# K splits of two batches and two mask sums moved to GpSimd in the last attention; four weight folds in the state space stage

## The edit

In the first expert stage only units 0 to 5 (batches 0 and 1) are split and only the masks of batches 0 and 1 are summed; `RESTS` goes from 6 buffers to 3. Units 6 to 11 are split by GpSimd alone, in four steps each, between the copies of V at the head of the last attention, and GpSimd then sums the masks of batches 2 and 3. SyncE waits for the 24 steps before it lays out `k_x` of batch 1, whose place holds the fp32 K of batches 2 and 3, and then lays out `k_y` of batch 2. All four pairs of folds are made in the state space stage, from four buffers.

```diff
-    HIDES = {0: 0, 1: 1, 3: 2, 5: 3}
-    HIGHS = ((0, 1, 2), (3, 4), (5, 6), (7, 8), (9, 10), (11,), (), ())
+    HIDES = {0: 0, 1: 1}
+    HIGHS = ((0, 1), (2,), (3,), (4,), (5,), (), (), ())
     MIDDLES = ((), (), *HIGHS[:6])
...
-                for u in range(UNITS):
+                for u in range(keys.ALONE):
                     keys.lowest(pool, u)
...
-                laid.ends_x(pool)
+                laid.end_x(pool, 0)
...
-    RESTS = 6
+    RESTS = 3
+    ALONE = 6
...
+    def alone(self, pool, u, step):
+        nc, (b, at) = self.nc, self.third(u)
+        if step == 0:
+            nc.gpsimd.tensor_copy(self.hi[:, b, at], self.k_f(u)).then_inc(self.k_alone, 1)
+        pool.wait_ge(self.k_alone, 4 * (u - self.ALONE) + step + (step == 0))
+        if step == 1:
+            nc.gpsimd.tensor_tensor(self.rest_alone[:, :], self.k_f(u), self.hi[:, b, at], ALU.subtract)\
+                .then_inc(self.k_alone, 1)
+        elif step == 2:
+            nc.gpsimd.tensor_copy(self.mid[:, b, at], self.rest_alone[:, :]).then_inc(self.k_alone, 1)
+        elif step == 3:
+            nc.gpsimd.tensor_tensor(self.low[:, b, at], self.rest_alone[:, :], self.mid[:, b, at], ALU.subtract)\
+                .then_inc(self.k_alone, 1)
+
+    def hide_alone(self, pool, b):
+        self.nc.gpsimd.tensor_tensor(self.hidden[:, b, :], self.hidden[:, b, :], self.attn_mask[:, :], ALU.add)\
+            .then_inc(self.hid_alone, 1)
...
-        FOLDS, SKIP = (12, 13), 14
+        FOLDS, SKIP = (11, 12, 13, 14), 15
...
-                    else:
-                        pe.wait_ge(keys.fold_read, 4)
...
-                    if i + LEAD == 4:
-                        keys.fold(pe, 2, back_ps)
-                    elif i + LEAD == 8:
-                        keys.fold(pe, 3, shift_ps)
...
     def third(self, sp):
+        sp.wait_ge(self.keys.k_alone, 4 * NKC)
+        sp.wait_ge(self.keys.hid_alone, 1)
         self.load_y(sp, 2)
...
+        SPLITS = {0: (0, 6), 1: (6, 10), **{m: (2 * m + 6, 2 * m + 8) for m in range(2, 9)}}
...
                     if n == 0:
+                        sp.wait_ge(keys.k_alone, 4 * (B * NKC - keys.ALONE))
+                        load_k_x(sp, 1)
                         laid.third(sp)
-                        load_k_x(sp, 1)
                     elif n == 3:
+                        sp.wait_ge(keys.hid_alone, 2)
                         sp.wait_ge(scores, 2 * KT)
...
+                    for k in range(*SPLITS.get(m, (0, 0))):
+                        keys.alone(pool, keys.ALONE + k // 4, k % 4)
+                    if m == 8:
+                        pool.wait_ge(keys.k_alone, 4 * (B * NKC - keys.ALONE))
+                        laid.end_x(pool, 1)
+                    elif m in (9, 10):
+                        keys.hide_alone(pool, m - 7)
```

More of the change, by code:

```diff
@@ L244, in gelu_experts @@
         keys.rests(r)
-        UNITS = B * NKC
         b2_in = r.sem("b2_in")
@@ L690, in __init__ @@
         self.w, self.bias = r.sb("w", [D, 3, D]), r.sb("bias", [D, 3])
-        self.both = r.sb("k_both", [D, 2 * G * S2L // 2])
-        self.k_f = self.both[:, 0:B * S2].rearrange("p (b n) -> p b n", b=B)
+        self.both = r.sb("k_both", [D, 2, G * S2L // 2])
         self.v = r.sb("v", [KP, B, KT, D])
@@ L706, in __init__ @@
          self.k_mm, self.k_read, self.k_high, self.k_left, self.k_mid, self.k_done, self.v_mm, self.v_read, self.hid,
-         self.hid_done, self.live_copied, self.fold_ready, self.fold_read, self.zeroed) = (
+         self.hid_done, self.live_copied, self.fold_ready, self.fold_read, self.zeroed, self.k_alone,
+         self.hid_alone) = (
             r.sem(n) for n in ("loaded", "masks_in", "consts", "seen", "counted", "live", "row_in", "spread", "k_mm",
                                "k_read", "k_high", "k_left", "k_mid", "k_done", "v_mm", "v_read", "hid", "hid_done",
-                               "live_copied", "fold_ready", "fold_read", "zeroed"))
+                               "live_copied", "fold_ready", "fold_read", "zeroed", "k_alone", "hid_alone"))
     def context(self, r, d):
@@ L716, in context, with factors @@
         self.fold_q, self.fold_o = r.sb("fold_q", [D, self.HX, D]), r.sb("fold_o", [D, self.HX, D])
-        self.w_left, self.w_right = (r.sb(n, [128, self.HX, D]) for n in ("w_left", "w_right"))
+    def factors(self, r):
+        self.factor = [r.sb(f"factor{i}", [128, self.HX, D]) for i in range(4)]
     def parts(self, r):
@@ L725, in rests, with k_f @@
         self.k_rest = [r.sb(f"k_rest{i}", [D, KC]) for i in range(self.RESTS)]
+    def k_f(self, u):
+        b, first = u // NKC, KC * (u % NKC) + S2 * (u // NKC % 2)
+        return self.both[:, b // 2, first:first + KC]
     def third(self, u):
@@ L742, in other_loads @@
         sp.dma_start(self.attn_u8[:, :, :], d["attn_keys"]).then_inc(self.masks_in, 16)
[L743 to L748, removed]
+        for n, key in enumerate(("L0_xattn_W_Q", "L0_xattn_W_K", "L0_xattn_W_V", "L0_xattn_W_fc")):
+            sp.dma_start(self.factor[n][:, :, :], d[key]).then_inc(self.fold_in[n // 2], 16)
     def live_to_row(self, sp):
@@ L779, in copy_k @@
         act.wait_ge(self.k_mm, u + 1)
-        self.nc.scalar.activation(self.k_f[:, b, at], self.k_ps[:, 0:KC], ACT.Identity,
+        self.nc.scalar.activation(self.k_f(u), self.k_ps[:, 0:KC], ACT.Identity,
                                   bias=self.bias[:, 1:2]).then_inc(self.k_read, 1)
@@ L795, in high @@
         nc, (b, at) = self.nc, self.third(u)
-        nc.vector.tensor_copy(self.hi[:, b, at], self.k_f[:, b, at]).then_inc(self.k_high, 1)
+        nc.vector.tensor_copy(self.hi[:, b, at], self.k_f(u)).then_inc(self.k_high, 1)
         if u >= self.RESTS:
@@ L799, in high @@
         dve.wait_ge(self.k_high, u + 1)
-        nc.vector.tensor_tensor(self.k_rest[u % self.RESTS][:, :], self.k_f[:, b, at], self.hi[:, b, at], ALU.subtract)\
+        nc.vector.tensor_tensor(self.k_rest[u % self.RESTS][:, :], self.k_f(u), self.hi[:, b, at], ALU.subtract)\
             .then_inc(self.k_left, 1)
@@ L839, in fold @@
             k = 4 * (n % 2) + h
-            mm = nc.tensor.matmul(bank[:, 128 * h:128 * h + 128], self.w_left[:, k, :],
-                                  self.w_right[:, k, :], start=True, stop=True)
+            mm = nc.tensor.matmul(bank[:, 128 * h:128 * h + 128], self.factor[n // 2 * 2][:, k, :],
+                                  self.factor[n // 2 * 2 + 1][:, k, :], start=True, stop=True)
         mm.then_inc(self.fold_ready, 1)
@@ L952, in mamba @@
         late_loads = ((skip, "L0_attn_D"), (w_out, "L0_attn_out_proj_w"), (b_out, "L0_attn_out_proj_b"))
+        keys.factors(r)
         bc_ps = [r.ps(f"bc{i}", [128, 512]) for i in range(2)]
@@ L1042, in _ @@
                         n = FOLDS.index(s)
-                        pe.wait_ge(*((keys.k_read, UNITS) if n == 0 else (keys.v_read, UNITS)))
-                        keys.fold(pe, n, (keys.k_ps, keys.v_ps)[n])
+                        if n < 2:
+                            pe.wait_ge((keys.k_read, keys.v_read)[n], UNITS)
+                        else:
+                            pe.wait_ge(keys.fold_read, n - 1)
+                        keys.fold(pe, n, (keys.k_ps, keys.v_ps)[n % 2])
                     elif s == SKIP:
-                        pe.wait_ge(keys.fold_read, 1)
+                        pe.wait_ge(keys.fold_read, 3)
                         pe.wait_ge(zx_done, 1)
@@ L1129, in _ @@
                         n = FOLDS.index(s - 1)
-                        keys.read_fold(act, n, (keys.k_ps, keys.v_ps)[n])
+                        keys.read_fold(act, n, (keys.k_ps, keys.v_ps)[n % 2])
             @block.gpsimd
@@ L1437, in turn_back @@
                         pe.wait_ge(u_done, n)
-                    else:
-                        pe.wait_ge(keys.fold_read, 3)
                     for g in range(NG):
@@ L1472, in copy_back @@
                     nc.scalar.activation(queries(n), back_ps[:, 0:HQ], ACT.Copy).then_inc(u_done, 1)
-                keys.read_fold(act, 2, back_ps)
-                keys.read_fold(act, 3, shift_ps)
                 for i in STEPS:
@@ L1588, in __init__ @@
         self.keys = keys
-        flat, n = keys.both[:, :].bitcast(BF16), Keys.G * S2L
-        self.k_x = [flat[:, n * i:n * i + n].rearrange("p (g c) -> p g c", g=Keys.G) for i in range(2)]
+        self.k_x = [keys.both[:, i, :].bitcast(BF16).rearrange("p (g c) -> p g c", g=Keys.G) for i in range(2)]
         self.k_y = [r.sb(f"k_y{i}", [128, Keys.G, S2L], BF16) for i in range(3)]
@@ L1594, in __init__, with end_x @@
         self.k_y_in = [r.sem(f"k_y_in{b}") for b in range(B)]
-    def ends_x(self, pool):
-        for side in self.k_x:
-            pool.memset(side[:, :, S2:S2L], 0.0).then_inc(self.ends_set, 1)
+    def end_x(self, pool, i):
+        pool.memset(self.k_x[i][:, :, S2:S2L], 0.0).then_inc(self.ends_set, 1)
     def ends_y(self, pool):
@@ L1745, in cross1 @@
         v_1 = r.sb("v_1", [KP, NV, HU, DH + 1])
```

(5 more changed lines are left out.)

## The computation

```python
# L1_xattn, T2 = 1500 keys, 32 heads, dh = 4
kp = ctx @ Wk + bk;  vp = ctx @ Wv + bv
scores = einsum('bqhd,bkhd->bhqk', qp, kp) / sqrt(dh)
scores = where(key_padding_mask | attn_mask, NEG, scores)
y = einsum('bhqk,bkhd->bqhd', softmax(scores), vp) @ Wo + bo
# L0_xattn
Q = x @ W_Q;  K = ctx @ W_K;  V = ctx @ W_V;  out = softmax(Q K^T * SCALE) V @ W_fc
```

## Baseline

| what | value |
|---|---|
| median of 2 runs | 514.16 us (513.97 to 514.34) |
| the profiled execution's own time | 512.08 us |
| span of its slowest core | 510.4 us |
| PE / DVE / ACT / POOL busy | 472.0 / 336.0 / 248.8 / 137.9 us |
| first expert stage | from 195.1 us |
| recurrence | from 238.4 us |
| last attention, main block | from 267.3 us |
| PEclk in slices 21 and 22 (255 to 281 us) | 7, 7 |
| PEclk in slices 23 to 37 | 9 each |

### Its profile

How to read it: one execution, slowest core, us unless ns; L and a number is a source line. 1 busy time by engine, 2 the same in 40 slices (tenths; PEclk the granted TensorE clock), 3 DMA queues, 4 the chain that set the end, 5 groups by cost and what they waited for, 6 DMA issues and landing times. The chain is left out here.

```text
span 510.4 us, 9127 instructions; the slowest of 8 cores (490.3 to 510.4 us)
## 1 busy us (share of the span) xinstructions
PE 472.0 (92%) x3106; PEld 325.5 (64%) x3106; DVE 336.0 (66%) x762; ACT 248.8 (49%) x484; POOL 137.9 (27%) x257
## 2 busy tenths in 40 slices
PE   9699869999999988998759899999999999997996
PEld 8366467999999877997647643434344343334885
DVE  5667819877887723796558967778787777411442
ACT  4889531433333433564559055466657545563321
POOL 1164401766666533364200011111111111110100
PEclk9889998888888877788977999999999999999899
DMA  6830213332000005865400063000540230000700
GB/s 144 263 67 1 82 53 96 111 107 91 0 3 1 0 1 127 226 148 144 100 16 1 9 144 85 1 2 1 122 116 1 49 74 2 2 1 1 231 17 9
DMA packets 21239, 33.85 MB, mean 66 GB/s; under 512 B 5417, under 2 KB 13150, under 8 KB 21194
## 3 DMA queue, kind: packets, MB, share of 16 engines
q1 hardware_dynamic: 20794, 32.44, 24.4%
q0 software_dynamic: 400, 0.84, 0.8%
HBM read 20.50 MB, written 0.11 MB: 40 GB/s over the span
## 5 line engine op out<-in xcount | busy, mean ns | idle before, releaser
L1953 ACT ACTIVATE cross_p<-cross_s_ps 125x896 f32<-125x896 f32 x96 | 88.0, 917 | 87.6 <-PE cross_s_ps L1872 87.6
L1999 DVE TENSOR_TENSOR cross_top<-cross_a_ps,cross_top 125x448 f32<-125x448 f32 x158 | 91.1, 618 | 32.1 <-PE cross_a_ps L1830 31.6
L1495 POOL TENSOR_TENSOR cross_ring<-cross_ring,cross_shift 125x224 f32<-125x224 f32 x87 | 63.5, 764 | 43.6 <-ACT cross_shift L1467 43.6
L1975 POOL COPY cross_v<-all_v 125x64 f32<-125x64 f32 x96 | 22.5, 237 | 167.3 <-PE cross_o_ps L1891 167.2
L1429 PE MATMUL cross_o_ps<-cross_ctx_n,cross_ring 125*112 125x129 f32 x384 | 66.4, 309 | 0.5 <-ACT cross_ring L1480 0.5
L1429 PEld LDWEIGHTS cross_o_ps<-cross_ctx_n,cross_ring 125*112 125x112 f32 x384 | 61.9, 206 | 4.7 <-ACT cross_ring L1480 1.3
L1392 PE MATMUL cross_s_ps<-cross_q,context_ctx_t 128*125 128x224 f32 x192 | 57.8, 401 | 1.5 <-PEq L31 1.5
L1891 PE MATMUL cross_o_ps<-cross_p,cross_v 125*20 125x224 f32 x768 | 55.3, 360 | 0.7 <-ACT cross_p L1953 0.7
L1872 PE MATMUL cross_s_ps<-cross_s_x,all_k_both 128*128 128x448 bf16 x192 | 53.0, 358 | 0.0
L1872 PE MATMUL cross_s_ps<-cross_s_y,keys_k_y 128*128 128x448 bf16 x192 | 52.0, 353 | 0.1
L1509 DVE SCALAR_TENSOR_TENSOR cross_ring<-cross_mask,cross_s_ps 125x224 f32<-125x224 uint8 x96 | 36.7, 383 | 20.7 <-PE cross_s_ps L1392 19.7
(11 more groups left out here) (345 smaller groups left out, 762.4 us busy)
## 6 DMA issues: line engine op xcount, KB each, us to landing
experts_w<-in_L_ffn_W SPq DMA_DIRECT2D x8, 512.0 KB, 9.8
cross_ctx_n<-in_ctx_n SPq DMA_DIRECT2D x4, 750.0 KB
all_k_both<-keys_k_hi SPq DMA_DIRECT2D x32, 93.8 KB
all_k_both<-keys_k_mid SPq DMA_DIRECT2D x32, 93.8 KB
cross_mask<-in_mask SPq DMA_DIRECT2D x4, 656.2 KB
keys_k_y<-all_hidden SPq DMA_DIRECT2D x4, 656.2 KB
context_ctx_t<-in_ctx_t SPq DMA_DIRECT2D x3, 750.0 KB, 8.6
experts_gu<-in_L_ffn_gate_up_w SPq DMA_DIRECT2D x4, 512.0 KB
```

Source lines behind the costliest of these rows:

```text
L1495: nc.gpsimd.tensor_tensor(ring[:, m % RING, :], ring[:, m % RING, :], shift[m // KT % 2][:, :], ALU.add).then_inc(shifted_p, 1)
L1953: nc.scalar.activation(p[m % NP][:, :, :], s_ps[0:KP, GU * (m % 2):GU * (m % 2) + GU, 0:GQ], ACT.Exp)\
L1975: nc.gpsimd.tensor_copy(v_1[:, m % NV, :, 0:DH], keys.v[:, n // 2, t, first:first + HU * DH] .rearrange("p (h c) -> p h c", h=HU)).then_in ...
L1999: nc.vector.tensor_tensor(top[n % 2][:, k, :], bank, top[n % 2][:, k, :], ALU.max)\
```

## On the chip

The kernel now needs 1.1% less time.

The changed kernel took 509.84 us (median of 11 executions), the kernel before 513.32 us (median of 10): the ratio is 0.9888, with a 95% interval of 0.9835 to 0.9942. The forecast was 528 us, slower by over 2%. The profiled execution of the changed kernel took 509.19 us. All ratios here leave out executions in which one die (cores 0 to 3, or 4 to 7) lagged behind the other at a lower clock, so they are not the quotients of the medians beside them (0.993 here).

The account below looks back on a forecast made before the run. The prediction took TensorE to bound the last attention and the expert stage. It summed 514.2 + 11.2 (wait) + 2 (restart) + 2 (SyncE's copies) - 0.8 (expert tail, folds) = 528.6 us and predicted 528 us, 521 to 533.

Parts of the forecast that it names:

- the starting value: Whole kernel: 514.2 us taken as the time of the kernel before, to which all terms were added.
- the two terms of the expert stage: Expert stage: about 0.5 us gained at TensorE's tail by taking work from VectorE; 2 us lost to SyncE's later copies.
- SyncE's key copies start 11.2 us later, and TensorE waits as long: Head of last attention: 25 copies wait for GpSimd's 24th step, start near 302.8; TensorE stands for about 11 us.
- three tiles and a finish: Last attention: third product's end put near 300.8, counting back from the matmul at 314.79 by 1.75 us each.
- The restart at a lower clock: Last attention, after TensorE's wait for the second unit's shift rows: a lower granted clock adds some 2 us.
- TensorE is the limit of the expert stage, and SyncE adds 2 us to it: Expert stage: relieving VectorE gives only about 0.5 us; SyncE's second row of copies ends near 239.5, adding 2 us.
- The folds gain 0.3 us: Folds moved to the state space stage: a gain of 0.3 us.
- The rival that the prediction named: Last attention: faster copies or early GpSimd, shift rows only 5 us late, expert stage not held; about 519 us; within 2%: 0.19.

## Afterwards

### Why the prediction was wrong, and what of it held

The main cause of the measured outcome is two effects of opposite sign. The first is the change's own cost: it makes TensorE wait for 11.2 us in the last attention and costs about 14 us on a core at full clock (505.5 us, against 491.3 us for the kernel before on another chip; 13.7 us where both ran on one chip). The second is the clock of the kernel before at the measurement that was compared. In its profiled execution six of eight cores had lost about 20 us to a granted clock of 0.81 through the first attention and the first expert stage, and all ten of its executions took 511.28 us or more, where it took 496.8 us on a chip on which the clock stayed up. 11 of 12 executions of the changed kernel had no such loss. In medians the two are 509.84 - 496.78 = 13.1 us of cost and 513.32 - 496.78 = 16.5 us of lost clock, and their difference is the 3.5 us by which the changed kernel measured faster.

The first effect is shown by runs: the moved splits alone cost 14.0 and 14.9 us on cores that kept their clock (two chips), the moved folds nothing. Of the second it is shown that it was the clock. Whether the change took the low clock away is open: all ten executions of one kernel against one in twelve of the other speaks for it on that occasion, but on another chip the changed kernel lost its clock on 14 of 48 cores, and the gain did not come back.

**The step that failed: the starting value, with a term for the clock put at nothing.** The prediction added its terms to 514.2 us as if this were the kernel's own time, drew its rows from core 4, the slowest, and so took the low clock over into the changed kernel without a reason. But core 4 ran at about 0.8 of the clock from 80 to 235 us while core 0 of the same execution was at 1.00 up to the expert stage and had a span of 490.3 us. At full clock the kernel before takes 496.8 us (median of 25 executions on one chip), and 496.8 + 11.2 + 2 + 2 - 0.8 = 511.2 us, against 509.8 us measured. That this comes so near is in part luck: the two terms of the expert stage were missed by 4.1 and 2.6 us in opposite directions, and a wait of 1.3 us for VectorE was left out (below). The low clock did not hide a missing cost either: on a third chip, cores at a low clock had a median of 513.0 us with the splits moved and 503.6 us before, so that the change costs some 9.5 us there too. The spans and clocks of the eight cores stood in the profile before, and the prediction did not use them.

**SyncE's key copies start 11.2 us later, and TensorE waits as long.** The size held. From the first shift rows to the start of the copies the prediction had 302.8 - 289.47 = 13.3 us, and 13.0 us was measured. The copies took 20.9 us (forecast 20.7), and TensorE stood for 11.2 us. The working was less exact than its result. It put the end of the third product at 300.8 us, by "three tiles and a finish" of 1.75 us back from 314.79; 300.8 is eight tiles back, and the trace of the kernel before has that end at 299.9 us. Nor did the third product time the last six steps of GpSimd: in the changed kernel they ran back to back from the end of the first product on (279.84 to 285.62 us on core 6), at GpSimd's own pace. That the order of the queue is the cause of the wait, and not GpSimd's work by itself, is shown by the changed kernel with the second shift rows issued ahead of the copies: it took 496.77 us, a ratio of 1.0026 to the kernel before, where the moved splits with the order of the change had 1.0264.

**The restart at a lower clock, 2 us.** This held. On core 6, from the second unit's first matmul at 309.74 to the third tile's at 315.64 it took 5.9 us; two tiles of 1.75 us, less the 0.39 us between the two sides of a tile, are 3.1 us, with 0.3 us for the opening matmul of the unit 3.4 us. So the restart cost about 2.5 us.

**TensorE is the limit of the expert stage, and SyncE adds 2 us to it.** The first half was wrong at full clock, the second right in kind. On core 4, at 0.81, TensorE waited for ScalarE for only 0.2 us in the expert loop; on core 0, at 1.00, for 4.2 us in all and up to 1.4 us in an expert. ScalarE's middle parts of K stand there ahead of its GELUs and wait for VectorE. Taking the splits away brought the stage's last add from 38.6 to 34.0 us after its start, 4.6 us and not 0.5. All of it was lost again to SyncE, whose copies wait for the split K of unit 5, the last that is left in this stage, and end at 38.8 us instead of 37.4: the stage took 40.0 us before and after. So the two terms, -0.5 and +2, should have been -4.6 and +4.6.

**The folds gain 0.3 us.** Too small to be seen: with the folds alone moved the ratio was 0.9992, with an interval of half a per cent.

**The rival that the prediction named.** It was a shorter wait, with about 519 us. The wait was as long as forecast; the other side came from the clock, which the prediction did not name.

**Left out: VectorE at the head of the last attention.** Its six bf16 products there took 1.43 us in the kernel before and take 2.69 us beside GpSimd's splits (core 0; the kernel with the folds alone moved has 1.43 us again). TensorE's first score waits for them, 1.92 us instead of 0.66 us, and this is 1.3 of the 1.4 us that the attention loses up to its first shift rows. The 2.7 us stood in every run with the moved splits, and the 1.43 us in every run without. Kernel before, core 0:

```profile
247.51 1.43 DVE L1982 TENSOR_SCALAR cross_s_y<-all_q_y,all_own_y 128x224 bf16<-128x224 bf16 x6 [1.26 <-PEq L31]
```

Changed kernel, core 0:

```profile
248.63 2.69 DVE L2009 TENSOR_SCALAR cross_s_y<-all_q_y,all_own_y 128x224 bf16<-128x224 bf16 x6 [1.27 <-PEq L31]
```

The Trainium skill has a rule for it ("SBUF — State Buffer", section "Who interferes with whom"): VectorE and GpSimd share a pair of SBUF ports, which an operation like tensor_scalar can take in its two-port modes, and the other engine is then blocked. The trace agrees for these six; VectorE's maxima of the same stage, which read PSUM and one SBUF operand, kept their 618 ns.

**What stays open.** Why the kernel before lost its clock at 80 us in its first profile, at the end of two dense bursts of folds, while later profiles show a fall at about 193 us or none. The folds are not needed for a fall (it came in the expert stage with the folds away), and they did not bring one on the chip where 194 of 200 cores of the kernel before stayed at full clock. No later profile has a fall at 80 us, so whether the folds set it off there is neither shown nor refuted. It is also open whether the moved splits, which lighten the expert stage, make a fall there rarer. On two chips the clock was low on 40 of 88 and 26 of 88 cores of the kernel before, on 40 of 56 and 20 of 48 with the folds alone moved, but on 14 of 48 cores of the changed kernel and 13 of 56 with the splits alone moved. Cores fall together and the executions are few, so these counts are a hint and no more.

### What to carry to other kernels

Compare the spans and clocks of all cores before taking a time as the kernel's own. Where cores of one execution differ by 20 us at different clocks, predict from a core at full clock, and say what the clock adds. Work moved to an idle engine costs what it holds up in an in-order queue behind it: here GpSimd had the time for its 24 steps, but 25 copies were parked ahead of three small rows that the critical engine needed, and issuing the small rows first gave 12.7 us back (505.5 to 492.8 us on cores at full clock). A gap of 0.2 us before a matmul that waits for a transfer is no slack: here 11.2 us of later issue came out as a wait of 11.2 us.

### What the runs showed of the hardware that was not expected

- A granted clock of 0.81 in whole stages, beside the two levels 1.0 and 0.5. It goes by pairs of cores: of 0 and 1, 2 and 3, 4 and 5, 6 and 7 never was one low (under 0.945) and the other not, in 120 executions. In the kernel before, cores 2 and 3 had 0.919 and cores 0 and 1 of the same die 0.976 and 0.971.
- The Trainium skill names a peak-current limit of 13/16 of the clock, 0.8125, once three cores of a die run dense matmuls ("TensorE: Matmul & The Clock Gate", section "Seeing it yourself"). The value agrees. The page says that it takes the whole die; in the first profile two cores of a die stayed at 1.00 beside two at 0.81, and in 25 of 45 executions with a low pair the other pair of the same die was not low; the measurement decides. That the 0.81 of these runs is this limit is not shown otherwise.
- It differs between chips and occasions more than between kernels: mean clocks were low on 6 of 200 cores of the kernel before on one chip, on 40 of 88 and 26 of 88 on two others, and on 6 of 8 in its first profile. A fall through the first attention and the expert stage cost 19.9 us. A fall from 193 us on cost 12 to 16 us (six cores with spans of 501.9 to 506.4 us beside one that kept its clock and took 490.1 us).
